# Routing and sending the second FFN by halves, its chunk table and its counts made differently

## The diff under test

In the second FFN everything from the output of the attention to the sends is done for blocks 0 to 3 and for blocks 4 to 7 by themselves. The order of all four compute engines is rewritten so that the first half's attention, residual, normalisation, routing and sends come ahead, and the second half's attention lies between. `SENDS` lists twelve parts, six choices of the first half, then six of the second; each is four sends. The slots of the second half go on where the first half's end (`later_slots`). GpSimd takes the powers for the second half between sends: `power2(1)` after four, `power_of(3, 1)` after ten. It makes the split of the shared weights right behind the addition of ctx.

Gamma and beta move to VectorE, in two operations for a block (`centre`, `scale`) that take the place of ScalarE's affine step; two blocks of the next normalisation move from ScalarE to VectorE. Logits are made with tokens on the partitions at once, four blocks by sixteen products, so the copy and the turning back go. `nth` is made by a scan on VectorE, with a row of ones that has a zero where a token begins. The counts are made by TensorE alone: one product with the triangular matrix and one for each block with ones, which spreads the block's choices over all later ones, in one pass (float32r) instead of two. The gates' sum is divided out after the pick. `chunk_table` compares on 32 partitions, and a 32x32 turn brings the sums to one partition; for the second FFN it does so for both halves and adds, and it stands before the last part's values. The first FFN gets the scan, the counts, the table and the pick too, but isn't halved.

TensorE's order between the first scores and the chunks is: phi 0, 1; scores 0, 1; gx of the first half; scores 2, 3; turns 0, 1; phi 2, 3; weigh 0, 1; turns 2, 3; weigh 2, 3; scores 4; means; scores 5; spreads; scores 6; gx of the second half; output 0, 1; turn 4; scores 7; turn 5; weigh 4; turning h of the first half; weigh 5; turn 6; logits of the first half; turn 7; weigh 6, 7; counts; means; spreads; shared up 0; output 2, 3; shared up 1; turning h of the second half; shared down 0; logits, counts; then the other shared products. ScalarE loads the table of functions for the exponential ahead of the scores, and between the halves those for sigmoid, silu, sigmoid and silu. The core of the diff (VectorE's order in full, the rest cut):

```diff
+        SENDS = [(k, g) for g in range(2) for k in range(TOPK1)]
+        def half_sent(k, g):
+            i = BUFS * g + k % BUFS
+            return rows_sent[i], 16 * (B // 2) * (k // BUFS + 1) + (16 * B if i < TOPK[0] else 0)
...
-                    nc.gpsimd.tensor_tensor(rank[1 - at][:, :, 16:16 + ne], rank[at][:, :, 16:16 + ne],
-                                            rank[at][:, :, 16 - far:16 - far + ne], ALU.add).then_inc(pool_step, 1)
...
+                    for i, (k, g) in enumerate(SENDS):
+                        pool.wait_ge(slots_made, TOPK[0] + i + 1)
+                        for b in range(4 * g, 4 * g + 4):
+                            if k == 0:
+                                pool.wait_ge(h_staged, B + b + 1)
+                            send_rows(k, b)
+                            if (i, b) == (0, 3):
+                                power2(1)
+                            if (i, b) == (2, 1):
+                                power_of(3, 1)
                 def send(i, r, ahead):
...
+                    for u in range(2):
+                        pool.wait_ge(s_w_hi, u + 1)
+                        nc.gpsimd.tensor_tensor(w_lo[u][:], up_raw[u][:], w_hi[u][:].bitcast(f32), ALU.subtract)\
+                            .then_inc(s_w_split, 1)
...
+                    power_of(3, 0)
...
+                link(nc.vector.tensor_tensor_scan(row(at), row(new_token[n]), row(chosen), 0.0, ALU.mult, ALU.add))
+                link(nc.vector.tensor_tensor(row(at), row(at), row(chosen), ALU.mult))
...
+                pick_from(slot_f[:, bs, 0:ne], pick[0], slot_k[:, bs])
+                link(nc.vector.tensor_scalar(slot_i[:, k, bs], slot_k[:, bs], float(ROW0[n]), None, ALU.add))
+                pick_from(values, pick[1], gate_k[:, bs])
+                nc.vector.scalar_tensor_tensor(out=staged[:, bs, k % BUFS, D], in0=gate_k[:, bs], scalar=factor,
+                                               in1=grec[:, bs], op0=ALU.mult, op1=ALU.mult).then_inc(slots_made, 1)
...
+                    link(nc.vector.tensor_tensor(over, ends.unsqueeze(1).to_broadcast([SQUARE, 2, ne]), at, ALU.is_le))
+                    link(nc.vector.tensor_reduce(sums[i][:, :, 0], over, AX.X, ALU.add))
+                    link(nc.vector.transpose(sums_T[i][:].rearrange("p j e -> p (j e)"),
+                                             sums[i][:].rearrange("p j e -> p (j e)")))
...
+                    link(nc.vector.tensor_tensor(expert, of_part[0], of_part[1], ALU.add))
...
+            def stage_values(i):
+                k, h = SENDS[i]
+                bs = slice(4 * h, 4 * h + 4)
+                if k >= BUFS:
+                    dve.wait_ge(*half_sent(k - BUFS, h))
+                    link(nc.vector.tensor_copy(staged[:, bs, k - BUFS, D + 1].bitcast(i32), ids[:, k - BUFS, bs]))
+                pick_values(1, k, bs, score[:, bs, 0:E1], ROUTE_SCALE)
...
+                    stage_values(6)
+                    shared_hid(1)
+                    stage_values(7)
+                    stage_values(8)
+                    shared_hid(2)
+                    stage_values(9)
+                    shared_hid(3)
+                    stage_values(10)
+                    chunk_table(1, 2)
+                    stage_values(11)
                     add_banks(y_turned, 1, 4)
 
...
                 row_max(0)
                 row_max(1)
+                normalise(0)
+                normalise(1)
+                add_gx(0)
+                row_max(2)
+                row_max(3)
+                normalise(2)
+                normalise(3)
+                tx_statistics(0)
+                tx_statistics(1)
+                tx_statistics(2)
+                tx_statistics(3)
+                mean_rows(0)
+                row_max(4)
+                spread_rows(0)
+                centre(0)
+                variance(0)
+                centre(1)
+                normalise(4)
+                scale(0)
+                scale(1)
+                row_max(5)
+                row_max(6)
+                add_gx(1)
                 add_out(0)
                 add_out(1)
+                variances(3, 0)
+                normalise(5)
+                row_max(7)
+                shifts1(3, 0)
+                normalise_two((2, 3))
+                normalise(6)
+                normalise(7)
+                split_rows(1, 0)
+                split_rows(1, 1)
+                tx_statistics(4)
+                tx_statistics(5)
+                sum_logits(0)
+                choose(0)
+                tx_statistics(6)
+                tx_statistics(7)
+                mean_rows(1)
+                dve.wait_ge(ranked, 2)
+                first_slots(1, slice(0, 4), RANKS[1][0], 4, HALF)
+                number_half(0)
+                stage_values(0)
+                spread_rows(1)
+                stage_values(1)
+                centre(2)
+                variance(1)
+                centre(3)
+                stage_values(2)
+                scale(2)
+                scale(3)
+                add_out(2)
+                add_out(3)
+                variances(3, 1)
+                stage_values(3)
+                shifts1(3, 1)
+                normalise_two(BY_DVE)
+                shared_hid(0)
+                split_rows(1, 2)
+                split_rows(1, 3)
+                stage_values(4)
+                stage_values(5)
+                sum_logits(1)
+                choose(1)
+                number_half(1)
+                dve.wait_ge(ranked, 3)
+                later_slots()
...
+                nc.tensor.matmul(bank[home][:, 0:blocks * ne], before_r[:], chosen[:, bs], start=True, stop=False,
+                                 skip_group_check=True)
+                for b in range(bs.stop):
+                    behind = max(b + 1 - bs.start, 0)
+                    last = nc.tensor.matmul(bank[home][:, behind * ne:(blocks + 1) * ne], ones_r[:],
+                                            chosen[:, b:b + 1].to_broadcast([P, blocks + 1 - behind, ne]),
+                                            start=False, stop=b == bs.stop - 1, skip_group_check=True)
+                last.then_inc(ranked, 1)
...
```

More of the change, by code:

```diff
@@ L802, in _, with stage @@
-                for b in range(B):
-                    if n == 1 and b % 2 == 0 and b < 4:
-                        shared_silu(b // 2)
+                def stage(b):
                     copies = min(TOPK[n], BUFS)
@@ new lines, in stage_next, with sigmoid @@
+                def stage_next(b):
+                    nc.scalar.activation(staged[:, b, :, 0:D],
+                                         h_sb[:, b].unsqueeze(1).to_broadcast([P, BUFS, D]), ACT.Copy)\
+                        .then_inc(h_staged, 1)
+                def sigmoid(g):
+                    act.wait_ge(act_gate_in, g + 2)
+                    bs = slice(4 * g, 4 * g + 4)
+                    nc.scalar.activation(score[:, bs, 0:E1], pick[0][:, bs],
+                                         ACT.Sigmoid).then_inc(act_gate_out, 1)
@@ new lines, in _ @@
+                normalise_group(2, 0)
+                copy_phi(0)
+                normalise_group(2, 1)
+                copy_phi(1)
+                act.wait_ge(s_up_in, 64)
+                for u in range(2):
+                    nc.scalar.activation(w_hi[u][:], up_raw[u][:], ACT.Copy).then_inc(s_w_hi, 1)
+                for b in range(4):
+                    exps(b)
+                copy_phi(2)
+                copy_pT(0)
+                copy_phi(3)
+                copy_pT(1)
+                copy_tx(0)
@@ new lines, in logits_by_expert @@
+            def logits_by_expert(half):
+                pe.wait_ge(hT_lo_made, 2 * half + 2)
+                cols = slice(half * HALF, (half + 1) * HALF)
+                for k in range(KB):
+                    for x in (hT_hi, hT_lo):
+                        last = nc.tensor.matmul(bank[BY_EXPERT[half]][0:2 * E0, :], rw[0][:, k], x[:, k, cols],
+                                                start=(k == 0 and x is hT_hi), stop=(k == KB - 1 and x is hT_lo))
+                last.then_inc(lgT_done, 1)
@@ new lines, in _, with shared_up @@
+            ALL = slice(0, B)
+            def shared_up(q):
+                half, u = q // 2, q % 2
+                pe.wait_ge(s_w_split, u + 1)
+                cols = slice(half * HALF, (half + 1) * HALF)
+                for m, done in enumerate((s_g_done, s_u_done)):
+                    if q:
+                        pe.wait_ge((s_silu, s_u_copied)[m], q)
+                    for k in range(KB):
+                        wc = slice((m * KB + k) * P, (m * KB + k + 1) * P)
+                        last = three_passes(bank[SHARED_UP[half][m]][:], (w_hi[u][:, wc], w_lo[u][:, wc]),
+                                            (hT_hi[:, k, cols], hT_lo[:, k, cols]), k == 0, k == KB - 1)
+                    last.then_inc(done, 1)
@@ new lines, in _ @@
+                turn_probs(0)
+                turn_probs(1)
```

(24 more changed lines are left out.)

912 lines of the change are left out of this document (465 added, 447 removed).

## The program it belongs to

```
x = x + conv_attention(ctx, ctx, layernorm(x))
x = x + ffn0(layernorm(x))                  # 8 experts, 2 for each token
x = x + latent_attention(layernorm(x), ctx) + ctx
x = x + ffn1(layernorm(x))                  # 32 experts, 6 for each token, and a shared one

# ffn1: scores = sigmoid(x @ gate); of 8 groups of 4 experts the 4 best by their maximum,
# of what they hold the 6 best; w = 2.5 * scores / sum of the six
# y = sum_e w_e * (silu(x w11_e) * (x w33_e)) w22_e, and a shared expert of 256 for all tokens
# latent_attention, for each block of 128 tokens by itself, over its 256 columns: softmax(theta phi) g
# (64 latents x 256), a normalisation over all of these, gamma, beta, relu, an output product
```

## Baseline

| what | value |
|---|---|
| median of three runs | 436.21 us |
| the profiled execution, its whole time | 435.86 us |
| its span, first to last instruction | 434.1 us |
| busy: TensorE, VectorE, ScalarE, GpSimd | 286.5, 243.3, 174.1, 225.4 us |
| mean granted clock of TensorE | 0.819 of full |
| sends of routed rows (line 665), both FFNs | 64, 65.4 us busy |
| sends of results (line 683) | 88, 91.0 us busy |

### One profiled run, no edit

One profiled execution on the slowest core, in us unless ns is written; L12 is line 12 of the kernel. 1 busy time (PEld: TensorE's weight loads), 2 busy tenths in 40 slices (PEclk: granted clock), 3 DMA queues, 4 the chain that ended last, 5 costly groups with the idle time before them and its releaser, 6 DMA issues.

```text
span 434.1 us, 5040 instructions
## 1 busy us (share of the span) xinstructions
PE 286.5 (66%) x1416; PEld 205.5 (47%) x1416; DVE 243.3 (56%) x659; ACT 174.1 (40%) x378; POOL 225.4 (52%) x253
## 2 busy tenths in 40 slices
PE   0899957202899993299927836621834899998800
PEld 0444433102798881065513524321734899997700
DVE  3599986721353432643667699515412476665467
ACT  2400005501456443254655661201412868886600
POOL 2578821177044654240064045777776667778840
PEclk9999985655999998595975887955866999999955
DMA  7566798424567514999933001343347955699499
GB/s 229 154 169 169 198 298 249 135 99 116 166 198 230 169 45 147 327 321 307 309 116 96 26 1 61 121 144 132 121 144 225 301 164 152 195 293 285 132 376 306
DMA packets 66062, 80.56 MB, mean 186 GB/s; under 512 B 7643, under 2 KB 55061, under 8 KB 66035
## 3 DMA queue, kind: packets, MB, share of 16 engines
q1 hardware_dynamic: 56547, 62.45, 48.9%
q0 software_dynamic: 7296, 16.93, 11.4%
q10 hardware_dynamic: 2192, 0.86, 0.8%
HBM read 43.70 MB, written 38.01 MB: 188 GB/s over the span
## 4 chain that ended last, share of the span: by engine, by line
PE 40%; POOL 18%; DVE 15%; DMA 11%; issue 11%; ACT 4%; SPq 0%; POOLq 0%; DVEq 0%
POOL rows_s L665 12%; PE banks L1557 6%; DMA y_s<-y_sb,place 4%; PE banks L1431 4%; PE banks L1412 3%; PE banks L1432 3%; PE banks L1433 3%; POOL y_s L683 3%; PE banks L1413 3%; PE banks L1414 3%; PE banks L1524 3%; PE banks L1444 2%; PE banks L1644 2%; PE banks L1624 2%; DMA staged<-y_s 2%
## 5 line engine op out<-in xcount | busy, mean ns | idle before, releaser
L683 POOL DMA_INDIRECT y_s<-y_sb,place x88 | 91.0, 1034 | 48.3 <-ACT y_sb L840 24.0
L665 POOL DMA_INDIRECT rows_s<-staged,slot_i x64 | 65.4, 1022 | 28.1 <-issue 27.8
L1431 PE MATMUL banks<-xT_hi,w_hi 128*128 128x224 f32 (+1 forms) x192 | 64.4, 335 | 4.8 <-DVE w_lo L1241 4.5
L1524 PE MATMUL banks<-ident,rowbuf 112*128 112x112 f32 (+1 forms) x176 | 25.7, 278 | 51.1 <-DMA rowbuf<-rows_s 35.6
L1432 PE MATMUL banks<-xT_lo,w_hi 128*128 128x224 f32 (+1 forms) x192 | 57.1, 297 | 0.0
L1433 PE MATMUL banks<-xT_hi,w_lo 128*128 128x224 f32 (+1 forms) x192 | 56.8, 296 | 0.0
L826 ACT ACTIVATE xT_hi<-banks 128x448 fp32r<-128x448 f32 (+1 forms) x40 | 22.9, 574 | 57.3 <-PE banks L1524 55.9
L1557 PE MATMUL banks<-down_raw,hid 128*104 128x256 f32 (+1 forms) x176 | 44.0, 381 | 2.7 <-DVE hid L1263 2.7
L1524 PEld LDWEIGHTS banks<-ident,rowbuf 112*128 112x128 f32 (+1 forms) x176 | 20.1, 153 | 53.3 <-DMA rowbuf<-rows_s 20.8
L1431 PEld LDWEIGHTS banks<-xT_hi,w_hi 128*128 128x128 f32 x192 | 39.0, 203 | 10.3 <-DVE w_lo L1241 7.3
L840 ACT ACTIVATE y_sb<-banks,meta 112x256 f32<-112x256 f32 (+1 forms) x88 | 36.4, 472 | 9.1 <-PE banks L1557 8.7
(11 more groups left out here) (221 smaller groups left out, 576.4 us busy)
## 6 DMA issues: line engine op xcount, KB each, us to landing
rows_s<-empty SPq DMA_DIRECT2D x5, 2730.0 KB
up_raw<-in_up SPq DMA_DIRECT2D x38, 256.0 KB, 4.7
rowbuf<-rows_s SPq DMA_DIRECT2D x32, 227.5 KB, 3.5
down_raw<-in_down SPq DMA_DIRECT2D x38, 128.0 KB, 4.3
rows_s<-empty SPq DMA_DIRECT2D x7, 633.8 KB
rowbuf<-rows_s SPq DMA_DIRECT2D x8, 316.9 KB
toep<-filt_s SPq DMA_DIRECT2D x16, 128.0 KB, 3.1
h_sb<-y_s SPq DMA_DIRECT2D x4, 512.0 KB, 4.6
```

The costliest lines, as they stand in the source:

```text
L665: nc.gpsimd.indirect_dma_start(out=rows_s, out_offset=bass.IndirectOffsetOnAxis(ap=slot_i[:, k, b:b + 1], axis=0), in_=staged[:, b, k % BU ...
L683: nc.gpsimd.indirect_dma_start(out=y_s[n], out_offset=bass.IndirectOffsetOnAxis(ap=place[slot][0:TILE[n], t:t + 1], axis=0), in_=y_sb[slot ...
L1431: nc.tensor.matmul(out, wh, xh, start=start, stop=False)
L1524: last = nc.tensor.transpose(turned(n, slot % 2)[:, k, t * TILE[n]:(t + 1) * TILE[n]], rowbuf[slot][0:TILE[n], t, k * P:(k + 1) * P], iden ...
```

## Forecast, written ahead of the run

GpSimd's 48 second-FFN sends were taken as the bound; the sixth chunk 16.3 us earlier gave span 434.1 - 16.3 = 417.8, 419.9 against the median, and 419.0 with a better clock. Range 411 to 428, with 416 to 423 at 0.55.

## Measured

Faster: a run takes 3.7% less time than it did.

The changed kernel takes 419.08 us (median of four, 418.31 to 421.62) beside 435.73 of the kernel before on the same chip: a ratio of 0.963, 95% interval 0.958 to 0.967, so 16.3 us less. The prediction was 419.0. The profiled execution took 418.31 us for a span of 416.5. Some executions of most of these kernels, the one before among them, are 1.5% or more above the fastest of their kernel, most of them at a lower granted clock; medians count them (four of seven in combo_again), ratios leave them out, and of a profile of such an execution (table_early, changed_again, combo_again) only stretches are read here.

A forecast was written before the change was run, and what follows sets the result against it.

The forecast's parts named there:

- Step 1: Attention of the first four blocks on TensorE at 0.70 clock: statistics of the fourth block at 204.5 us.
- step 2: Port shared by VectorE and GpSimd: first probabilities collide with the ctx addition, 0 to 2.5 us, about 1 in the sum.
- Step 3: VectorE's list from the statistics to stage_values(6): 63.2 us of work plus 8.5 of waits, ending at 276.2.
- Step 7: Parts priced at nothing: shared products, activation table loads (2.6 us if uncovered), first-FFN counts (-0.7 to +0.5), later loads (0 to +3).
- Step 4: GpSimd's second-FFN sends: first about 238.7, some 4 us slack before send 25, last ending 306.8 instead of 326.8.
- Step 5: VectorE from stage_values(6) to the first chunk: 25 us, chunk 0 at 301.2; the 32x32 turn worth 0 (-1 to +1).
- Step 6: TensorE's chunks 0 to 4: rows hidden, turn of chunk 5 at 315.5 instead of 331.8, 16.3 us gained.
- (A): GpSimd's sends bind after all, chunk 5 waits for its rows: 411 to 416 us; chance 0.17.
- (B): TensorE stays at half clock through the interleaving, list 11 us later, gain 4 to 6: 430 us; chance 0.07.
- (C): Port or queue cost of 4 to 8 us, including a short stall of a power: 423 to 428; chance 0.14.
- (D): Linked VectorE operations wait for GpSimd's sends, 54 us more, 473 us, slower than before; chance 0.05.
- (E): GpSimd stalls at power_of(3, 1) for the second half's variance: up to 419.9 + 0.9; counted within 416 to 423, 0.55.

The follow-up runs named there:

- combo_again: Second run of the changed kernel with chunk table and add_banks moved ahead and GpSimd's ctx addition held behind the fourth probability pair: 417.50 us, 0.947 of the kernel before.
- table_early: Changed kernel with the second FFN's chunk table put ahead of stage_values(10): 415.74 us, 0.963 of the kernel before.
- changed_again: The changed kernel as it is, run again on another chip: 418.75 us, 0.960 of the kernel before.
- port_free: Changed kernel with GpSimd's addition of ctx waiting for the fourth pair of probability operations: 415.03 us, 0.957 of the kernel before.
- hold_4: Changed kernel with GpSimd's part 4 (17th to 20th send) waiting for the second half's choice: 417.95 us, 0.974 of the kernel before.
- hold_3: Changed kernel with GpSimd's sends from part 3 (13th send) waiting for the second half's choice: 425.34 us, 0.985 of the kernel before.
- table_row: Changed kernel with the second FFN's chunk-table comparison back on one partition instead of 32 with a turn: 422.70 us, 0.977 of the kernel before.
- banks_early: Changed kernel with chunk table ahead of stage_values(10) and add_banks ahead of stage_values(11): 416.85 us, 0.970 of the kernel before.
- hold_all: Changed kernel with no second-FFN send until the second half's choice, its powers first, values of parts 3 to 5 later: 436.56 us, 1.006 of the kernel before.

## Looking back

### Why the prediction was right, step by step

*Step 1 and step 2* gave 204.5 for the statistics of the fourth block; it was 203.7. Two sizes in it were off and cancelled. TensorE had 0.97 of full clock from 190 to 207, not the 0.70 that was taken over from the kernel before; and the port cost 2.3 us (port_free) instead of the 1 in the sum, near the upper end of its bounds: the first two pairs of probability operations took 3.05 us more than 0.62 each. Taken singly, the first three of these four operations took 1.59, 1.35 and 1.17 us, and each ended 0.15 or 0.16 us after the GpSimd operation beside it (at 190.29, 191.57 and 192.84). The Trainium skill, "SBUF — State Buffer", section "SBUF: two separate sides", has the shared pair as an exclusive lock for the whole instruction. The measurement agrees with it: 2.3 of the 2.5 us that stood there by its rule alone.

*Step 3*, VectorE's list: `stage_values(6)` was put at 276.2 and ended at 277.0, but that is two errors that nearly cancelled. Its waits from 203.7 on were 13.8 us in all and not the 8.5 of the sum, just under the 14 that the prediction gave as a sign of being wrong, and its work was 59.5 us and not 63.2 (58.6 to 59.6 in the other profiles). Of the waits 2.0 us weren't listed (gx 0.72, probabilities 0.69, counts 0.59), and the longest was for the sigmoid of the first half:

```profile
224.56 1.28 ACT L772 ACT_TABLE_LOAD   x1
...
228.96 0.28 DVE L1292 TENSOR_REDUCE gmax<-score 128x32 f32<-128x128 f32 x1 [2.04 <-ACT score L943]
```

ScalarE loads the sigmoid's table here without any idle time before, and copies ahead of the sigmoid. Step 7 had put the loads at nothing because idle time covers them; this one wasn't covered. What it cost, at most its 1.28 us, no run tests. The scan of 128 elements by blocks, which had no row, took 0.42 us, as assumed. The shared product didn't hold `output(2)`: TensorE stood idle for 2.8 us ahead of that, for ScalarE's `rectify`.

*Step 4*: first send at 240.04 (238.7), gap ahead of the 25th of 4.34 us (about 4), last send over at 308.03 (306.8). Neither power stalled, though the second came only 0.1 us after its variance and not 1 to 2. hold_4 and hold_3 show that the slack is slack.

*Step 5* came out as 26.05 us instead of 25, because the 32nd send took 3.72 us from its start to its landing, where the earlier trace rows had 2.48; in the kernel before these times range from 2.42 to 4.73 us, so that one row was no price. With the 0.8 us of step 3 the first turn was at 303.03 and not at 301.2. That the table would be worth 0 "as a part" held against the place it had before; on its new place it's on the path, as table_row shows.

*Step 6* is the one whose size was wrong, and its error was made good behind it. The turn of chunk 5 came at 318.01, 2.5 us later than 315.5: 0.8 of it from step 3, 1.0 from step 5, and 0.7 since TensorE, after its wait of 11.6 us, ran at 1.2 GHz until 312 (0.41 us for a product of 224 columns, 0.27 behind that), in the kernel before only until 308. The gain at that place was 13.8, not 16.3. But from there to the end it took 98.5 us where it was 102.3 in the kernel before, and step 6 had taken this as unchanged. TensorE of the kernel before, in order of time, and a product of the changed kernel behind its turn of chunk 5, show why:

```profile
331.79 0.98 PE L1524 MATMUL banks<-ident,rowbuf 112*128 112x112 f32 x4 [5.73 <-DMA rowbuf<-rows_s]
...
332.78 0.41 PE L1432 MATMUL banks<-xT_lo,w_hi 128*128 128x224 f32 x1
...
335.12 0.56 PE L1524 MATMUL banks<-ident,rowbuf 112*128 112x112 f32 x4
...
347.26 1.12 PE L1557 MATMUL banks<-down_raw,hid 128*112 128x256 f32 x4 [1.23 <-DVE hid L1263]
...
395.83 1.12 PE L1557 MATMUL banks<-down_raw,hid 128*112 128x256 f32 x4 [1.29 <-DVE hid L1263]
```

```profile
318.52 0.28 PE L1641 MATMUL banks<-xT_lo,w_hi 128*128 128x224 f32 x1
```

Both kernels do the same here, a turn and twelve products up to the turn of chunk 6. But after its wait of 5.73 us TensorE of the kernel before has a granted clock of 0.50 (1.2 GHz) from 331.8 to 335.1, and the changed kernel, which doesn't wait, full clock from 318 to 320: so chunk 6 followed 3.33 us behind chunk 5 there and 1.74 here. The forecast had this in kind, with the 0.9 us that it took off for a better clock; it was 1.6. The other part wasn't foreseen: the kernel before lost 2.7 us to waits for `hid` later on, the changed kernel 0.15. That this goes with the change isn't shown, since changed_again has 1.7 us of such waits. By the spans the gain was 17.6 us, where the sum had 16.3 and the forecast 17.2. The mechanism was right: the sends left the chain, and VectorE's list took their place. That the figure fits to a few tenths is partly luck: 2.5 us that were missing at the turn of chunk 5 stand against 3.8 gained behind it, of which the forecast had 0.9.

*Step 7*: the first phi product starts at 182.06 us and not at 181.90, so the edits in the first FFN, put at 0, cost or gained nothing that can be told from the spread (180.6 to 182.8 in the variants that leave the first FFN alone).

*Rivals.* (A), sends bind, was not the case here but is the next thing: banks_early meets it. (B), 1.2 GHz through much of the first half, happened in single executions: table_early's and combo_again's profiles have 26.4 us to the statistics instead of 21.7 and 19.3, with a granted clock of 0.50 (1.2 GHz) from 182 to 190 us. The changed kernel's own profile has a part of it, behind the statistics: a granted clock of 0.53 from 206 to 224, where hold_3 has 0.91 and 3 us less of waits in VectorE's list. (C) was right in the port's price and wrong in the total. (D) didn't happen: beside the sends a `pick` takes 0.29 us, as it does without. (E): both powers found their variance ready.

### What to carry to other kernels

A queue that sends row by row can end earlier if it's given work earlier, even if the engine that makes the work then does everything in halves: hold_all has the halves without the head start, and none of the gain. Before moving an operation under another engine's long one, look at whether both go through the port that VectorE and GpSimd share; one added wait on GpSimd was worth 2.3 us up to the first statistics here. And fill a wait for landings with the work that stands behind it (the chunk table here); when the chunks then start to wait for rows, as in banks_early, the next microseconds have to come from the sending queue. Before taking the time behind a mark as unchanged, look at the clock there in both kernels: 1.6 us of the gain lay in it here.

### What the runs showed of the hardware

A pair of tensor_scalar operations of 256 elements takes 0.62 us by itself. Beside GpSimd's addition of two tiles of 2048 elements and its two subtractions of 512, three of them took 1.59, 1.35 and 1.17 us, each up to the end of the GpSimd operation, though GpSimd's addition took 4.51 and 4.52 us with and without them: only VectorE paid. The reciprocal ahead of them, within the same addition, took its usual 0.17. From the start of an indirect send to its landing it was 2.42 to 3.84 us over the 48 sends of the second FFN in the changed kernel. Plain float32 counts took 0.80 us for the product with the triangular matrix where float32r took 0.48 at the same place.
